# First attention: score and maximum matmuls as 32-row tiles in place of zero-padded 128-row keys

## The diff under test

The copies of the keys go, and with them their zeroing, their DMAs and the waits on both. Every max matmul and every score matmul reads its pair's 32 partitions in place. The order of the max units within a group changes from pair by pair to a rotation of the pairs, offset by two from that of the scores. The zeroing that attention B needs in its buffers, before two memsets of 64 rows on VectorE at the end of attention A, is now a zeroing of the whole buffers on GpSimd near the kernel's start.

```diff
-        KP = [[Q2[p // 2][:, p % 2, :] for p in range(GP)],
-              [K2[p // 2][:, p % 2, :] for p in range(GP)],
-              [WL[:, 2 * p:2 * p + 2].rearrange("p j q n -> p (j q n)") for p in range(GP)]]
-        KP.append(KP[0])
...
+        def max_place(n):
+
+            return n // (GP * TT), (n + 2) % GP, n // GP % TT
...
-            def copy_pairs(g):
...
-                    sp.dma_start(KP[g][p][rows].bitcast(F32), KS[g][rows].bitcast(F32)).then_inc(pairs_in, 16)
...
-            def pairs_zero(g):
-                for p in range(GP):
-                    last = nc.gpsimd.memset(KP[g][p].bitcast(F32), 0.0)
-                last.then_inc(pairs_set, 1)
+            def zero_stack(stack):
+
+                for r in R:
+                    last = nc.gpsimd.memset(stack[r][:].bitcast(F32), 0.0)
+                last.then_inc(stacks_set, 1)
...
-                pool.wait_ge(s_filled, 3 * GP * TT)
                 nc.gpsimd.tensor_tensor(WL[:, j:j + 2], WQK[:, j:j + 2], WH[:, j:j + 2].bitcast(F32), ALU.subtract)\
...
-            for b in range(2 * BPG):
+            for b in range(BPG):
+                root(b)
+            zero_stack(K2)
+            zero_stack(Q2)
+            for b in range(BPG, 2 * BPG):
                 root(b)
             norm(1, range(1, BPG))
-            pairs_zero(0)
...
             def max_unit(n):
-                g, p, qt = n // (GP * TT), n // TT % GP, n % TT
+                g, p, qt = max_place(n)
                 wait(pe, max_reduced, n - 2)
-                tokens = slice(qt * P, (qt + 1) * P)
-                if n < 6:
-
-                    pe.wait_ge(stacked, 2)
-                    rows = slice(32 * p, 32 * p + 32)
-                    q, k = QS[g][rows, tokens], KS[g][rows, :]
-                else:
-                    pe.wait_ge(pairs_in, 16 * GP * (g + 1))
-                    q, k = QS[g][:, tokens], KP[g][p]
-                nc.tensor.matmul(pM[n % 3][:], q, k, start=True, stop=True).then_inc(max_filled, 1)
+                pe.wait_ge(stacked, 2 * g + 2)
+                rows = slice(32 * p, 32 * p + 32)
+                nc.tensor.matmul(pM[n % 3][:], QS[g][rows, qt * P:(qt + 1) * P], KS[g][rows, :], start=True, stop=True)\
+                    .then_inc(max_filled, 1)
...
-                pe.wait_ge(pairs_in, 16 * GP * (g + 1))
-                nc.tensor.matmul(score_bank(n)[:], KP[g][p][:, kt * P:(kt + 1) * P], QS[g], start=True, stop=True)\
+                rows = slice(32 * p, 32 * p + 32)
+                nc.tensor.matmul(score_bank(n)[:], KS[g][rows, kt * P:(kt + 1) * P], QS[g][rows, :], start=True, stop=True)\
                     .then_inc(s_filled, 1)
...
-            def zero_rows(stack):
-
-
-                dve.wait_ge(s_filled, 2 * GP * TT if stack is K2 else UNITS)
-                nc.vector.memset(stack[1][DB:].bitcast(F32), 0.0).then_inc(stacks_set, 1)
```

More of the change, by code:

```diff
@@ L282, in program @@
         stacked = sem("a_stacked")
-        pairs_set = sem("a_pairs_set")
-        pairs_in = sem("a_pairs_in")
         max_filled = sem("a_max_filled")
@@ L384, in load_batches @@
                 sp.dma_start(dst, src).then_inc(xa_in[b], 16)
-            def copy_pairs(g):
-                sp.wait_ge(stacked, 2 * g + 2)
-                if g < 3:
-                    sp.wait_ge(pairs_set, g + 1)
-                else:
-                    sp.wait_ge(s_filled, GP * TT)
-                for p in range(GP):
-                    rows = slice(32 * p, 32 * p + 32)
-                    sp.dma_start(KP[g][p][rows].bitcast(F32), KS[g][rows].bitcast(F32)).then_inc(pairs_in, 16)
             def copy_high(i):
@@ L425, in _ @@
             sp.dma_start(WQK[:], d["wqk_b"]).then_inc(b_w_in, 16)
-            for g in range(NG):
-                copy_pairs(g)
             sp.wait_ge(stacks_set, 2)
@@ L617, in _ @@
             norm(2)
-            pairs_zero(1)
             bias_x()
@@ L621, in _ @@
                 root(b)
-            pairs_zero(2)
             norm(3)
@@ L1387, in reduce_unit @@
             def reduce_unit(n):
-                g, p, qt = n // (GP * TT), n // TT % GP, n % TT
+                g, p, qt = max_place(n)
                 dve.wait_ge(max_filled, n + 1)
-                if p == 0 and qt == 0:
+                if n % (GP * TT) == 0:
                     wait(dve, max_turned, g - 1)
@@ L1617, in _ @@
                 if k == FFN_STEP + 14:
-                    zero_rows(K2)
                     pick_rows()
-                if k == UNITS + 2:
-                    zero_rows(Q2)
             x_middle(1)
```

## What the kernel has to compute

```python
qkv = x @ qkv_w.T + qkv_b                 # x is layer-normed, [8, 512, 128]
q = q * cos + rotate_half(q) * sin        # k likewise
attn = einsum('abhqd,abhkd->abhqk', q, k) * 8 ** -0.5
attn = softmax(attn, axis=-1)
out = einsum('abhqk,bhkd->abhqd', attn, v)
```

## Where the time went without the edit

| | before |
|---|---|
| time, median of 3 runs (lowest to highest) | 249.43 us (248.03 to 254.42) |
| span of the profiled execution, slowest core | 248.0 us (cores 241.1 to 248.0) |
| busy: TensorE / weight load / VectorE / ScalarE / GpSimd | 223.6 / 145.1 / 162.6 / 144.0 / 114.0 us |
| max matmuls (L726) on the chain that ended last | 8% |
| score matmuls (L762) on that chain | 7% |
| products with the values (L771) on that chain | 6% |
| max reductions (L1393, VectorE) x64 | 42.4 us, 685 ns each |
| exponentials (L1172, ScalarE) x64 | 36.7 us, 601 ns each |
| idle of VectorE before L1393, mostly for L726 | 15.9 us |
| idle of ScalarE before L1172, mostly for L762 | 20.7 us |

### One profiled run, no edit

The page is one execution under the profiler, slowest core; times in us unless marked ns, Lnnn a source line. Parts: engine busy times, 40 slices in busy tenths (PEclk is TensorE's granted clock), DMA queues, the critical chain, the costliest instruction groups (busy, mean ns, idle before and its releaser), DMA issues.

```text
span 248.0 us, 4379 instructions; the slowest of 8 cores (241.1 to 248.0 us)
## 1 busy us (share of the span) xinstructions
PE 223.6 (90%) x1484; PEld 145.1 (58%) x1484; DVE 162.6 (66%) x388; ACT 144.0 (58%) x250; POOL 114.0 (46%) x189
## 2 busy tenths in 40 slices
PE   6486999889899999998789789999999999987995
PEld 6452466454354555454666465767666675755985
DVE  3398378896787868372563975848585776807471
ACT  2134123276585747857267798796968678645052
POOL 6167932999950000830242026447292735542072
PEclk9999558999999999999999999999999999999999
DMA  6999301001001000000000312062534435260001
GB/s 148 264 277 272 103 3 42 0 0 45 0 1 45 1 3 0 0 3 3 0 1 0 63 24 42 4 79 15 75 21 66 31 60 39 52 38 0 3 0 42
DMA packets 9877, 11.58 MB, mean 47 GB/s; under 512 B 1408, under 2 KB 7168, under 8 KB 9728
## 3 DMA queue, kind: packets, MB, share of 16 engines
q1 hardware_dynamic: 9856, 11.31, 24.1%
HBM read 6.32 MB, written 0.26 MB: 27 GB/s over the span
## 4 chain that ended last, share of the span: by engine, by line
PE 55%; DVE 15%; ACT 13%; issue 7%; DMA 6%; SPq 2%; POOL 0%; ACTq 0%; DVEq 0%
PE bank L726 8%; ACT b_k L1225 8%; PE bank L762 7%; PE bank L771 6%; DMA x_all<-in_x_all 4%; PE bank L921 4%; PE bank L732 3%; PE bank L996 3%; PE bank L685 2%; PE bank L848 2%; DVE b_k L1512 2%; ACT b_q L1225 2%; PE bank L955 2%; SPq L409 2%; PE bank L957 2%
## 5 line engine op out<-in xcount | busy, mean ns | idle before, releaser
L1393 DVE TENSOR_REDUCE a_neg_max<-bank 128x1 f32<-128x512 f32 x64 | 42.4, 685 | 15.9 <-PE bank L726 15.6
L1172 ACT ACTIVATE a_probs<-bank 128x512 f32<-128x512 f32 x64 | 36.7, 601 | 20.7 <-PE bank L762 19.7
L582 POOL TENSOR_SCALAR_AFFINE_SELECT a_probs<-a_probs 128x256 f32<-128x256 f32 x32 | 13.7, 429 | 48.5 <-ACT a_probs L1244 46.7
L555 POOL TENSOR_TENSOR f_rstd<-f_var,minus_half 128x2 f32<-128x2 f32 x8 | 5.5, 705 | 49.7 <-DVE f_var L1440 49.7
L732 PE MATMUL bank<-a_select 128*128 128x256 f32 x108 | 21.5, 327 | 3.4 <-ACT a_select L1261 3.4
L955 PE MATMUL bank<-b_q,b_k 128*128 128x512 f32 (+1 forms) x64 | 22.2, 358 | 1.1 <-ACT a_probs L1244 0.6
L732 PEld LDWEIGHTS bank<-a_select 128*128 128x128 f32 x108 | 17.8, 218 | 8.7 <-issue 4.2
L1512 DVE SCALAR_TENSOR_TENSOR b_k<-bank,later_consts,b_k 64x512 fp32r<-64x512 f32 x16 | 12.0, 748 | 16.0 <-ACT b_k L1225 15.9
L1225 ACT ACTIVATE b_k<-bank,later_consts 64x512 fp32r<-64x512 f32 x32 | 21.9, 683 | 0.8
L921 PE MATMUL bank<-b_k,b_q 128*128 128x256 f32 (+1 forms) x64 | 19.6, 367 | 1.5 <-ACT b_k L1225 0.3
L957 PE MATMUL bank<-b_q,b_k 128*128 128x512 f32 (+1 forms) x64 | 19.7, 324 | 0.0
(11 more groups left out here) (191 smaller groups left out, 520.9 us busy)
## 6 DMA issues: line engine op xcount, KB each, us to landing
b_q<-b_q SPq DMA_DIRECT2D x8, 256.0 KB, 4.0
x_all<-in_x_all SPq DMA_DIRECT2D x3, 512.0 KB, 11.4
a_probs<-b_recip_den SPq DMA_DIRECT2D x48, 32.0 KB, 3.3
b_raw<-in_wqk_b SPq DMA_DIRECT2D x1, 1024.0 KB, 14.4
wide_consts<-in_wide SPq DMA_DIRECT2D x1, 704.0 KB, 12.7
first_consts<-in_first SPq DMA_DIRECT2D x1, 516.5 KB, 7.7
x_all<-in_x_all SPq DMA_DIRECT2D x2, 256.0 KB, 2.9
fc_q<-in_fc_q SPq DMA_DIRECT2D x2, 256.0 KB, 12.2
```

Of the source, the lines that this page charges most:

```text
L1172: nc.scalar.activation(PR[kt][:, p, :], score_bank(n)[:], ACT.Exp, scale=SCALE_A).then_inc(exp_done, 1)
L1393: nc.vector.tensor_reduce(NMW[g % 2][:, qt, 32 * p:32 * p + 1], pM[n % 3][:], AX.X, ALU.max, negate=True)\
```

## Measured

The kernel now needs 8.6% more time.

The changed kernel takes 269.9 us (median of 5, 268.8 to 274.6) against 250.4 us (median of 5, 248.0 to 254.4) for the kernel before: a ratio of 1.086, with a 95% interval of 1.078 to 1.094. It is slower by 8.6%, where "about no change" was forecast. In some executions of any kernel a few cores run at a lower granted clock; the ratios with an interval leave those executions out (three of the five of the changed kernel), the medians and ranges don't.

The account below looks back on a forecast made before the run. The prediction took TensorE to set the pace between 50 and 100 us. Its terms, plus 3, minus 5, plus 3 and minus 1 us, summed to about zero, so 249.5 us, in a range of 243 to 259.

Parts of the forecast that it names:

- The sum of the terms, about zero: Over the whole kernel, the changes in time add up as plus 3, minus 5, plus 3, minus 1 us, about zero.
- Ten more units ahead of the first score pay 0.4 us each for changing shape, plus 3 us: Before the first score, ten more max matmuls go to 32-row tiles and back: 4 us, partly hidden, so plus 3 us.
- Overlapping pairs gain 5 us, pairs beside 128-row work lose 3: Later stretch: about 25 max-score pairs beside column-tiled work save 0.2 us each; about 18 beside 128-row work lose 0.15 each.
- Zeroing, copies and memsets give at most 1 us: Zeroing fits GpSimd's idle time near 8 to 14 us; dropped copies and VectorE memsets save at most 1 us.
- outside case: Beyond 38 us, 32-row tiles keep TensorE's clock low, doubling its work another ten us: about 258 us; chance 0.31.

## Looking back

### Why the prediction was wrong

The kernel was forecast at 249.5 us, in a range of 243 to 259, with "within 2%" the likeliest; it took 269.9 us, 8.6% more than before. The main cause: matmuls that use 32 of the 128 rows take TensorE's clock down to 1.2 GHz for long stretches of the first attention. The slowest core spent 79 us at the low clock (median) in place of 21, and a us at the low clock costs a core 0.33 us of span, which makes 19 of the 19.5 us.

- *The sum of the terms, about zero.* Right for cores at full clock, as far as a line can tell: straight lines through span and time at the low clock of all cores give 241.4 us before and, extrapolated, 241.8 after. The terms below came out smaller than forecast and offset each other.
- *Ten more units ahead of the first score pay 0.4 us each for changing shape, plus 3 us.* The cost of a change, 0.2 us each way, was right: with the max matmuls alone on 32 rows, starts lie 0.42 us apart in place of 0.23. Its share on the path was smaller: from the first max matmul to the first score it took 22.1 us before (20.9 to 43.0 on a core at full clock) and 23.5 after (22.3 to 45.8 on core 4), 1.4 us more.
- *Overlapping pairs gain 5 us, pairs beside 128-row work lose 3.* A max and a score matmul do start together, both at 66.46 us. Core 4 took 66.6 us from its first score to its last (45.8 to 112.4) against 63.0 before (43.0 to 106.0), with about 14 us of it at the low clock (0.87 over 54 us); taking 0.33 us for each of those leaves 62.0 (an estimate), a net of minus 1 where minus 2 was put. With max and score on the same 32 rows, so that nothing overlaps, the cores' line lies 4 us higher at full clock.
- *Zeroing, copies and memsets give at most 1 us.* Nothing in the traces speaks against it; it was not tried alone.
- *The step that failed: the sum had no term for TensorE's clock.* It was worked out as if the clock stayed where it was in the kernel before; that 32-row tiles might keep it low stood beside the sum as an outside case, for another ten us beyond 38 us and 258 us in all, and slower by over 2% had a chance of 0.31. What the runs showed in its place is a term of about 19 us: 79 us at 1.2 GHz on the slowest core in place of 21, at 0.33 us each. The outside case had the right kind of cause, and the wrong place and size. It took the clock of 0.56 at 30 to 40 us as the mark of the first 32-row units; but in the kernel before three of eight cores ran the same units at 1.00 there, and in the changed kernel all eight did, with 32-row max matmuls between 128-row filler. The clock fell behind that, at 44 to 49 us, where the filler had ended and the pairs began to overlap, and was up again on all cores by 64 us. Near 75 us it fell once more on five of eight cores, and on three of these it then stayed low for 60 us. A kernel that ends with its slowest core pays for the unluckiest of eight: in the profiled execution five cores took 247 to 250 us.

What the runs say about the cause: back-to-back matmuls on one group of 32 rows, appended to the unchanged kernel and with TensorE never idle, ran at 1.2 GHz for 36 us, and the clock came back when 128-row matmuls followed; two or four groups in turn held 2.4 GHz. With only the score matmuls narrowed, and the copies, the zeroing and the order of before kept, the kernel took 286.5 us; with only the max matmuls narrowed, 314.0 us. Making max and score share one row group, so that they cannot overlap, gave 299.8 us, with seven of eight cores at 1.2 GHz from 50 to 140 us. Adding 21 bursts of 128-row filler to the changed kernel, up to 14.5 us more work, cut the mean time at the low clock from 51 to 10 us a core and gave 257.5 and 258.6 us in two of four executions; in the other two one core still fell, and they took 280 us. Adding changes of shape alone to the kernel before cost 20 us at full clock, and in three of four executions the slowest core lost no more clock than before (17 to 21 us).

Idle time of TensorE alone does not tell what fell from what did not. At 40 to 50 us the changed kernel's cores were busy for 8.5 to 8.7 of 10 us and fell to means of 0.72 to 0.92; in the kernel before they were busy for 8.2 to 9.2 and stayed at 1.00. At 70 to 80 us the five cores that fell were busy for 9.27 to 9.30, and two that did not fall for less, 9.05 and 9.06. Still, ahead of the second fall core 0 was busy for 7.64 of 8 us (66 to 74), where it was for 7.96 in the kernel before, so that short gaps add to the fall is not excluded.

The zero rows of the padded keys bought nothing in arithmetic, but with the padded matmuls the clock was at 1.00 from 50 to 140 us on all eight cores, and narrowing either kind alone lost it. Three things stay open. In the changed kernel most 32-row matmuls run as pairs on two groups, and two groups in turn without a gap held the full clock; so what in its mix of pairs, single 32-row matmuls, changes of shape and waits lets the clock fall is not shown. Nor is why two of the five cores recovered at about 83 us and three did not, or how much of the fall the drains at changes of shape add.

### What to carry to other kernels

Zero padding to 128 rows is not waste if it holds TensorE's clock: before a matmul is narrowed, ask what the granted clock will be where narrow matmuls are most of the work, and pack two or four row groups side by side, without other work between them if possible. Wide work in between is no sure remedy: one 32-row matmul in turn with one on 128 rows ran at a granted clock of 0.50, while bursts of six wide ones held it on most cores, at a price of 11 us at full clock. Price each change between 32-row, 128-row and column-tiled matmuls at about 0.15 to 0.2 us, and keep equal shapes together. For a change into column-tiled work the changed kernel's rows show it: an overlapping pair is followed by such work after 0.43 us (66.46 to 66.89), where a matmul on 128 rows takes 0.23. Read clock and span of every core: a spread that goes with the clock is a clock problem, and the line of span against time at low clock tells what the change does without it.

### What the runs showed of the hardware

- A busy TensorE can run at 1.2 GHz: back-to-back matmuls on one group of 32 rows kept it busy for 36.0 of 36 us at a granted clock of 0.50. The Trainium skill ("TensorE: Matmul & The Clock Gate", Part 1) describes the gate as set by how busy TensorE has recently been; here TensorE was busy without a gap and its clock stayed low, so busy time alone does not tell the clock, and the measurement decides.
- Four 32-row matmuls in turn on four groups and four banks took 0.062 us each (258 in 16 us) against 0.226 us on 128 rows (58 in 13.1 us), 3.6 times the rate, at full clock.
- A 32-row matmul of 16 columns between two of 128 rows cost 0.3 us (19.6 us for 64 of them); since it streams 16 columns, next to all of that is put down to its two changes of shape.
- How much a us at the low clock costs depends on what else limits the kernel: 0.27 us before, 0.33 in the changed kernel, 0.41 where the max matmuls alone were narrow. These are slopes of lines through the cores' spans, and not durations of anything in a trace.
